# Selective-scan recurrence: the drive of the last token chunk as a matrix product, and small VectorE operations moved or reshaped

## The edit

- For the last token chunk (c = 3) no drive is made in SBUF. GpSimd multiplies the identity by a column of B (128x128, one tensor and a scalar per partition), for every state, and TensorE forms the product of a block of u with this diagonal where it transposed a drive before. ScalarE makes the other three chunks of every state. The product is an ordinary f32 matmul.
- The variance plus epsilon of the two norms, and the writing and stepping of the token numbers, move from VectorE to GpSimd, as two-tensor additions.
- The normalisation reads 1/sqrt(var) from PSUM, where a small copy puts it, as a scalar_tensor_tensor for each chunk.
- The gating of xc and the product u = dt xc become one instruction each over 128x1536 in place of three over 128x512.
- The router's bias is added by a one-row matmul; the choice of the expert works on the logits in PSUM with four fused instructions.
- Some fixed steps s move by one to three.

```diff
-            return (((2 * q, 0), (2 * q, 1), (2 * q, 2)), ((2 * q, 3), (2 * q + 1, 0), (2 * q + 1, 3)),
+            return (((2 * q, 0), (2 * q, 1), (2 * q, TC - 1)), ((2 * q, 2), (2 * q + 1, 0), (2 * q + 1, TC - 1)),
                     ((2 * q + 1, 1), (2 * q + 1, 2)))[r]
         def on_pool(n, c):
-            return n % 2 == 1 and c == TC - 1
+            return c == TC - 1
...
+            def rstd_from_moments(norm, b):
+                after(pool, norm.step, b, 2 * TC + 1)
+                pool.tensor_tensor(vare[:], mv[:, :, 1], eps[:], ALU.add).then_inc(norm.step.sem, 1)
+                after(pool, norm.step, b, 2 * TC + 2)
+                pool.tensor_tensor(rstd[:], vare[:], neg_half[:], ALU.pow).then_inc(norm.rstd.sem, 1)
+            def number_rows(b):
...
+                pool.tensor_tensor(xr[:, :, D:D + 1].bitcast(I32), token_i[:].unsqueeze(2),
+                                   no_number[:].unsqueeze(2).to_broadcast([P, TC, 1]), ALU.add).then_inc(numbered.sem, 1)
+                after(pool, numbered, b, 1)
+                pool.tensor_tensor(token_i[:], token_i[:], per_batch[:], ALU.add).then_inc(numbered.sem, 1)
...
-            def drive(b, par, n, c):
...
-                pool.tensor_tensor(dT[n % DRIVES][:, c, :], uT[par][:, c, :], bT[par][:, c, n:n + 1].to_broadcast([P, DI]),
-                                   ALU.mult).then_inc(driven_p.sem, 1)
+            def diagonal_of(par, n):
+                pool.tensor_scalar(b_diag[n % DRIVES][:], ident[:], bT[par][:, TC - 1, n:n + 1], 1.0,
+                                   ALU.mult, ALU.mult).then_inc(diagonal.sem, 1)
...
+            def normalise_from_psum(norm, b, dst, src):
+                after(dve, norm.rstd, b, 1)
+                dve.tensor_copy(psP[:, 0:TC], rstd[:]).then_inc(norm.up.sem, 1)
+                after(dve, norm.up, b, 1)
+                for c in range(TC):
+                    dve.scalar_tensor_tensor(out=dst[:, c, 0:D], in0=src[:, c, :], scalar=mv[:, c, 0:1],
+                                             in1=psP[:, c:c + 1].to_broadcast([P, D]),
+                                             op0=ALU.subtract, op1=ALU.mult).then_inc(norm.xn.sem, 1)
...
-                elif s in (76, 79, 82):
-                    dve.tensor_tensor(u[:, m, :], dt[par][:, m, :], xc[:, m, :], ALU.mult).then_inc(u_ready.sem, 1)
+                elif s == 82:
+                    dve.tensor_tensor(u[:], dt[par][:], xc[:], ALU.mult).then_inc(u_ready.sem, 1)
...
-                if s in (53, 56, 59):
-                    dve.scalar_tensor_tensor(out=xc[:, m, :], in0=work_a[:, m, :], scalar=1.0, in1=xc[:, m, :],
+                if s == 59:
+                    dve.scalar_tensor_tensor(out=xc[:], in0=work_a[:], scalar=1.0, in1=xc[:],
                                              op0=ALU.add, op1=ALU.mult).then_inc(xc_ready.sem, 1)
...
-                elif s == 113:
-                    dve.tensor_copy(xr[:, :, D:D + 1].bitcast(I32), token[:].unsqueeze(2)).then_inc(numbered.sem, 1)
-                    dve.tensor_scalar(token[:], token[:], float(T), None, ALU.add).then_inc(numbered.sem, 1)
...
-                dve.tensor_tensor(tie[:], logit[:], bc_e(top), ALU.is_equal).then_inc(route.sem, 1)
-                dve.tensor_tensor(rev[:], tie[:], falling[:].unsqueeze(1).to_broadcast([P, TC, E]), ALU.mult).then_inc(route.sem, 1)
+                for c in range(TC):
+                    dve.scalar_tensor_tensor(out=rev[:, c, :], in0=psP[:, c * E:(c + 1) * E], scalar=top[:, c:c + 1],
+                                             in1=falling[:], op0=ALU.is_equal, op1=ALU.mult).then_inc(route.sem, 1)
...
             def drive_up(b, par, v):
                 n = (2 * v + 1) // M3
-                after(pe, driven_a, b, acts_upto(n))
-                after(pe, driven_p, b, pools_upto(n))
+                after(pe, driven_a, b, (TC - 1) * (n + 1))
+                after(pe, diagonal, b, n + 1)
                 after(pe, scanned, b, v - 1)
                 for j, n, m in blocks(v):
-                    for c in range(TC):
-                        mm = pe.transpose(psD[v % 2][:, j, c * P:(c + 1) * P], dT[n % DRIVES][:, c, m * P:(m + 1) * P], ident[:])
+                    for c in range(TC - 1):
+                        pe.transpose(psD[v % 2][:, j, c * P:(c + 1) * P], dT[n % DRIVES][:, c, m * P:(m + 1) * P], ident[:])
+                    mm = pe.matmul(psD[v % 2][:, j, (TC - 1) * P:], uT[par][:, TC - 1, m * P:(m + 1) * P], b_diag[n % DRIVES][:],
+                                   start=True, stop=True)
```

More of the change, by code:

```diff
@@ L151, in tower @@
         xr = sb("xr", [P, TC, D + 1])
-        token = sb("token", [P, TC])
         token_i = sb("token_i", [P, TC], I32)
+        per_batch = sb("per_batch", [P, TC], I32)
+        eps = sb("eps", [P, TC])
+        ones_row = sb("ones_row", [1, P])
         xc = sb("xc", [P, M3, T])
@@ L170, in tower @@
         state = [sb(f"state{i}", [P, 2, T]) for i in range(STATES)]
-        dT = [sb(f"dT{i}", [P, TC, DI]) for i in range(DRIVES)]
+        dT = [sb(f"dT{i}", [P, TC - 1, DI]) for i in range(DRIVES)]
+        b_diag = [sb(f"b_diag{i}", [P, P]) for i in range(DRIVES)]
         c_ring = sb("c_ring", [P, 2 * CG, T])
@@ L303, in tower @@
         conv_tanh = sig("conv_tanh", M3)
-        xc_ready = sig("xc_ready", M3)
+        xc_ready = sig("xc_ready", 1)
         z_mm = sig("z_mm", TC)
@@ L314, in tower @@
         dt_ready = sig("dt_ready", M3)
-        u_ready = sig("u_ready", M3)
+        u_ready = sig("u_ready", 1)
         uT_mm = sig("uT_mm", M3)
@@ L323, in tower @@
         bT_ready = sig("bT_ready", 1)
-        driven_a = sig("driven_a", TC * NS - NS // 2)
-        driven_p = sig("driven_p", NS // 2)
+        driven_a = sig("driven_a", (TC - 1) * NS)
+        diagonal = sig("diagonal", NS)
         drive_ps = sig("drive_ps", UB)
@@ L398, in tower @@
         FILLS = 3
-        POOL_SETS = 14
-        DVE_SETS = DECAYS + 14
+        POOL_SETS = 15
+        DVE_SETS = DECAYS + 15
         DVE_SETS3 = 6
@@ L675, in _ @@
             pool.memset(no_number[:], 0).then_inc(pool_set.sem, 1)
-            pool.wait_ge(pool_set.sem, 9)
+            pool.memset(per_batch[:], T).then_inc(pool_set.sem, 1)
+            pool.memset(eps[:], EPS).then_inc(pool_set.sem, 1)
+            pool.wait_ge(pool_set.sem, 11)
             pool.affine_select(out=ident[:], in_=ident[:], compare_op=ALU.not_equal, fill=1.0, base=0,
@@ L742, in steps @@
                     if s < UB or nxt:
+                        mine = [n for n, c in drives_at(s) if on_pool(n, c)]
+                        if NS in mine and nxt:
+                            after(pool, bT_ready, b + 1, 1)
                         weigh(*unit_of(b, s))
[L744 to L748, removed]
+                        for n in mine:
+                            if n < NS:
+                                diagonal_of(par, n)
+                            elif nxt:
+                                diagonal_of(1 - par, n - NS)
+                    if s == 39 and nxt:
+                        rstd_from_moments(n1, b + 1)
                     if s == 40 and nxt:
-                        rstd_of(n1, b + 1, 0)
-                    if s == 41 and nxt:
                         copy_indices(b + 2)
[L753 to L756, removed]
+                    if 42 <= s < 42 + TC and nxt:
+                        gather_embedding(b + 2, s - 42)
+                    if s == 117:
+                        rstd_from_moments(n2, b)
+                    if s == 119:
+                        number_rows(b)
                     if s == UB + START - 1:
@@ L762, in _ @@
                 gather_embedding(0, c)
-            rstd_of(n1, 0, 0)
+            rstd_from_moments(n1, 0)
             copy_indices(1)
@@ L766, in _ @@
                 gather_embedding(1, c)
+            after(pool, bT_ready, 0, 1)
             for s in range(-5, 0):
@@ L769, in _ @@
                     if on_pool(n, c):
-                        drive(0, 0, n, c)
+                        diagonal_of(0, n)
             for s in range(START):
@@ L862, in prepare @@
                     act.activation(work_a[:, m, :], xc[:, m, :], ACT.Tanh).then_inc(conv_tanh.sem, 1)
-                if s in (58, 61, 90, 93):
-                    c = {58: 0, 61: 1, 90: 2, 93: 3}[s]
+                if s in (58, 61, 92, 95):
+                    c = {58: 0, 61: 1, 92: 2, 95: 3}[s]
                     after(act, z_mm, b, c + 1)
@@ L892, in prepare @@
                     act.activation(dt[par][:, m, :], psP[:], ACT.Copy).then_inc(dt_ready.sem, 1)
-                elif s in (84, 86, 88):
-                    m = (s - 84) // 2
+                elif s in (86, 88, 90):
+                    m = (s - 86) // 2
                     after(act, uT_mm, b, m + 1)
-                    after(act, driven_p, b - 1, 0)
+                    after(act, diagonal, b - 1, 0)
                     act.activation(uT[par][:, :, m * P:(m + 1) * P], psP[:].rearrange("p (c d) -> p c d", c=TC),
```

(70 more changed lines are left out.)

60 lines of the change are left out of this document (22 added, 38 removed).

## What the kernel has to compute

```python
def _layernorm(x, axis=-1, eps=1e-05):
    return (x - mean(x)) / jnp.sqrt(var(x) + eps)

# _L0_attn_ref, x is (16, 512, 192)
xc = silu(causal depthwise convolution of x_ssm, 4 taps)         # (16, 512, 384)
Bm, Cm = p[..., :64], p[..., 64:128]                            # p = xc @ xproj_w
dt = jax.nn.softplus(p[..., -1:] + dt_bias)
A = -jnp.exp(A_log)
def step(h, ins):                                               # h is (batch, 384, 64)
    xt, Bt, Ct, dtt = ins
    A_bar = jnp.exp(A * dtt[..., None])
    h = A_bar * h + dtt[..., None] * Bt[:, None, :] * xt[..., None]
    y = jnp.einsum('bn,bdn->bd', Ct, h)
    return (h, y)
y = (y + D * xc) * silu(z)
return y @ out_w

# _L0_ffn_ref, its router
route = softmax(hidden_states @ router_w + router_b)
max_prob, max_ind = max(route), argmax(route)
```

## Where the time went without the edit

| what | us |
|---|---|
| three runs, median (lowest to highest) | 7614.18 (7605.22 to 7615.9) |
| the profiled execution, its own time | 7610.66 |
| its span in the trace | 7608.9 |
| busy in the span: PE, DVE, ACT, POOL | 6074.0, 5865.2, 4770.9, 4316.3 |
| busy from 1000 to 1307 us, two neighbouring batches: PE, DVE, ACT, POOL | 246.32, 279.88, 265.57, 274.00 |
| mean granted TensorE clock | 0.899 of full speed |

### One profiled run, no edit

One profiled execution on the slowest core, in us unless ns is written; L12 is line 12 of the kernel. 1 busy time (PEld: TensorE's weight loads), 2 busy tenths in 40 slices (PEclk: granted clock), 3 DMA queues, 4 the chain that ended last, 5 costly groups with the idle time before them and its releaser, 6 DMA issues.

```text
span 7608.9 us, 112700 instructions
## 1 busy us (share of the span) xinstructions
PE 6074.0 (80%) x36676; PEld 4451.9 (59%) x36677; DVE 5865.2 (77%) x6194; ACT 4770.9 (63%) x8596; POOL 4316.3 (57%) x2424
## 2 busy tenths in 40 slices
PE   6878878778788788788787787498788888888888
PEld 4667677677677676677776776365334334334334
DVE  5998999899999989999998998222566666666666
ACT  5879889889788798798898898132122232232222
POOL 4889889889889888898898899222000000000000
PEclk9989999999899899899899899699788888888888
DMA  1111111111111111111111111311212112112112
GB/s 52 64 62 65 56 67 66 56 66 64 57 67 59 62 65 61 62 65 61 62 65 58 64 66 64 89 36 36 42 32 42 30 33 41 32 29 41 32 36 36
DMA packets 177519, 407.66 MB, mean 54 GB/s; under 512 B 18128, under 2 KB 136528, under 8 KB 144224
## 3 DMA queue, kind: packets, MB, share of 16 engines
q1 hardware_dynamic: 167200, 381.18, 17.2%
q0 software_dynamic: 9792, 20.10, 0.9%
HBM read 350.82 MB, written 50.40 MB: 53 GB/s over the span
## 4 chain that ended last, share of the span: by engine, by line
issue 49%; POOL 33%; PE 9%; ACT 5%; DVE 3%; SPq 1%; DMA 0%; POOLq 0%; DVEq 0%; ACTq 0%
POOL state L719 27%; POOL dT L727 4%; PE psW L1695 2%; ACT dT L844 2%; ACT decay L834 2%; DVE state L1077 1%; PE psY L1705 1%; PE psD L1502 1%; PE psC L1695 1%; POOL x_sorted L736 1%; PE psYT L1510 1%; POOL rows_in L704 1%; POOL rstd L691 0%; PE psB L1718 0%; SPq L571 0%
## 5 line engine op out<-in xcount | busy, mean ns | idle before, releaser
L719 POOL TENSOR_TENSOR state<-state,c_ring 128x1024 f32<-128x1024 f32 x1536 | 3633.8, 2387 | 492.3 <-DVE state L1077 486.7
L1077 DVE TENSOR_TENSOR_SCAN state<-decay,psD 128x1024 f32<-128x1024 f32 x1536 | 3423.1, 2270 | 307.2 <-PE psD L1502 216.2
L834 ACT ACTIVATE decay<-dt,a_neg 128x511 f32<-128x511 f32 x3072 | 2040.7, 715 | 616.2 <-DVE state L1077 614.7
L1502 PE MATMUL psD<-ident,dT 128*128 128x128 f32 x12288 | 1762.4, 290 | 733.9 <-DVE state L1077 717.3
L1502 PEld LDWEIGHTS psD<-ident,dT 128*128 128x128 f32 x12288 | 1478.6, 150 | 1008.5 <-DVE state L1077 769.9
L844 ACT ACTIVATE dT<-uT,bT 128x384 f32<-128x384 f32 x3584 | 1968.9, 607 | 0.0
L1510 PE MATMUL psYT<-ident,state 128*128 128x128 f32 x12288 | 1691.6, 284 | 126.6 <-POOL state L719 126.4
L1510 PEld LDWEIGHTS psYT<-ident,state 128*128 128x128 f32 x12288 | 1475.3, 148 | 164.8 <-POOL state L719 163.7
L691 POOL TENSOR_TENSOR rstd<-vare,neg_half 128x4 f32<-128x4 f32 x65 | 66.6, 1025 | 2222.8 <-DVE vare L1063 2222.8
L1006 ACT ACTIVATE pT<-psW 128x512 f32<-128x512 f32 x768 | 413.3, 598 | 304.0 <-PE psW L1796 303.5
L1020 ACT ACTIVATE th<-psW 128x512 f32<-128x512 f32 x144 | 86.0, 597 | 761.2 <-PE psW L1874 503.3
(11 more groups left out here) (266 smaller groups left out, 6098.0 us busy)
## 6 DMA issues: line engine op xcount, KB each, us to landing
c_ring<-c_dram SPq DMA_DIRECT2D x256, 1024.0 KB, 4.7
parts_dram<-parts SPq DMA_DIRECT2D x34, 576.0 KB, 3.7
qs<-parts_dram SPq DMA_DIRECT2D x102, 192.0 KB, 6.2
ks<-parts_dram SPq DMA_DIRECT2D x102, 192.0 KB, 12.1
xt_in<-x_sorted SPq DMA_DIRECT2D x72, 96.5 KB, 1.9
h_in<-h_dram SPq DMA_DIRECT2D x17, 384.0 KB, 3.4
y_in<-y_tok SPq DMA_DIRECT2D x17, 384.0 KB, 4.1
w_sb<-w SPq DMA_DIRECT2D x4, 1536.0 KB, 19.7
```

The costliest lines, as they stand in the source:

```text
L719: pool.tensor_tensor(state[v % STATES][:], state[v % STATES][:], by, ALU.mult).then_inc(weighed.sem, 1)
L834: last = act.activation(decay[v % DECAYS][:, j, 1:T], dt[par][:, m, 1:T], ACT.Exp, scale=a_neg[:, m, n:n + 1])
L1077: dve.tensor_tensor_scan(flat(state[v % STATES]), flat(decay[v % DECAYS]), flat(psD[v % 2]), 0.0, ALU.mult, ALU.add).then_inc(scanned.sem, 1)
L1502: mm = pe.transpose(psD[v % 2][:, j, c * P:(c + 1) * P], dT[n % DRIVES][:, c, m * P:(m + 1) * P], ident[:])
```

## On the chip

New time over old: 0.9648, so faster.

The changed kernel takes 7343.52 us (median of 4 runs, 7334.72 to 7354.26), the kernel before beside it 7613.1 us: a ratio of 0.9648, 95% interval 0.9631 to 0.9665, so 270 us less.

What follows compares the result with a forecast made beforehand. GpSimd and VectorE were taken to share the recurrence's bound. Per batch, 8 us of GpSimd work plus 30 us idle, less about 18 us kept, gave 20 us; times 16, 320 us: 7614 to about 7290 us, range 7180 to 7440.

Steps and rivals of the forecast that it cites:

- GpSimd bounds the recurrence and starves behind VectorE: Recurrence: GpSimd and VectorE share the bound; GpSimd's product takes 2389 ns per unit, and it idles 30 us per batch awaiting scans.
- 30 us of VectorE work per batch go: VectorE between scans: about 14 us from epsilon and token numbers, the rest from shortened norm, gating, u and router's choice.
- GpSimd saves 8 us per batch on the drive: GpSimd's drive: 32 drives of 844 ns (27 us) go; 64 diagonals of 281 ns (18 us) and additions (about 1 us) come.
- TensorE pays 0.11 to 0.16 us per unit and keeps some of the starving: TensorE's drive: two of sixteen transposes become ordinary matmuls, bringing TensorE to about 2.3 us per unit, as long as GpSimd's product.
- About 18 us per batch are kept by TensorE and the chains: Recurrence: TensorE's closeness and chains between engines keep about 18 us of the 8 us work and 30 us idle time removable.
- The way to the slower side: Drive: diagonals cost 27 us more per batch, TensorE delays scans 10 us; about 7 us per batch lost, 7730 us; slower 0.07.

## Review

### Why the prediction was right, and where it missed

The main cause: small VectorE instructions between the scans (adding epsilon, 4185 ns on the mean, and copying the token numbers, 4945 ns, for some 170 ns of work) had been held until GpSimd's run of products was over, and GpSimd, fed by the scans, then stood idle. Its idle time until a scan ends fell from 486.7 to 217.2 us, 269.5 us of the 270 us gained. With the reshaping and moving of VectorE's work alone the kernel took 7374.3 us (242 us less); with nothing but four 128x4 operations per batch moved to GpSimd, 7492.9 us (120 us less, GpSimd's wait 123 us less); and 96 such instructions added to the changed kernel, 16 us of work, cost 52 us. The other 122 of the 242 us (normalisation from PSUM, merged gating and u, router, moved steps) were not taken apart.

- **GpSimd bounds the recurrence and starves behind VectorE: held.** The product with C stayed at 2390 ns, and GpSimd's busy time too (4316.3 and 4317.1 us). Its idle time per batch was 30 us, of which the forecast's sum gives back 12 and leaves 18; 217.2 / 16 = 13.6 us are left.
- **30 us of VectorE work per batch go: too high.** VectorE's busy time fell by 5865.2 - 5508.8 = 356.4 us, 22 per batch. Adding epsilon and copying the token numbers left as forecast (213 us, 13 per batch). The gating of xc was counted as shortened and gave 1.6 us: three instructions of 2406 ns became one of 5607 ns, which still waits for GpSimd. The router's choice was counted too and gave next to nothing (105 us before, 102 after, all batches): the wait moved to instructions behind.
- **GpSimd saves 8 us per batch on the drive: this term was mis-sized.** A diagonal was put at a third of a 384-wide drive, 281 ns; it takes 405 ns on the mean. 64 of them cost 25.9 us per batch against 27.0 for 32 drives: 1 us saved, and the additions that moved to GpSimd take 0.8 of it. As a whole GpSimd's busy time did not fall.
- **TensorE pays 0.11 to 0.16 us per unit and keeps some of the starving: size just under, by the wrong working, weight too high.** Its busy time with the ordinary matmul is 261.5 us above that with a transpose in its place (which leaves B out of that chunk), 0.17 us per unit; the time differs by 23 us, 1.5 us per batch, and those two intervals touch. The forecast took one longer weight load for each product; the trace has two loads and two passes (6144 for 3072 products), each pass about 0.11 us behind the one before. That the size came near is luck.
- **About 18 us per batch are kept by TensorE and the chains.** 13.6 us stayed as GpSimd's idle time; with transposes in place of the products it is 13.1 (209.5 / 16), so little of it is TensorE's doing. The forecast had one sum for both, and put it 4 us too high, which made up for part of what the diagonals did not bring.
- **The way to the slower side** asked for diagonals as dear as the drives they replace, 842 ns each, and TensorE's matmuls holding the scans up by another 10 us. The diagonals took 405 ns. The scans do wait 6 us per batch more for drives (306.3 us in place of 216.2), but with the old drive put back, where TensorE transposes as before, they wait nearly as long (303.3), and GpSimd's idle time fell in both.

20 us per batch were forecast (7290 us), 17 came (7343.5): the 8 us of GpSimd's work are missing, and its wait for scans gave back 16.8 us (269.5 / 16) where the forecast's sum has 12 (30 - 18). The main mechanism was right and two terms of the sum were off in opposite directions, so that the total lies this near is in part luck. What the diagonals bring is small on top of the rest: without them the kernel takes 7374.3 us, 31 us more, while on the kernel before they alone bring 84 us, as the waits that they shorten are partly the same.

### What to carry to other kernels

Where VectorE and GpSimd run side by side, compare each small VectorE instruction's mean time with its shortest: a factor of twenty and more, as here (4185 ns against 169), is a wait, and its price is what the engine behind VectorE loses, not the instruction's own time. Take such instructions off (to GpSimd itself, or with an operand in PSUM) rather than make them smaller; merging three into one saves only if the one does not wait as long as the three did. Then look at the instructions behind them: in the router the wait only moved on. And size a narrower instruction by a row of its own kind, not by its share of the elements.

### What was not expected of the hardware

- A held VectorE instruction can wait past the ends of several GpSimd instructions. In the kernel before, the copy of the token numbers took up to 6361 ns and the addition of epsilon up to 7707, past two or three ends each time that GpSimd's run was long; all that were held ended with the run.
- This is no rule for every instruction. Of the 45 held gatings over 128x512 in the kernel before (680 ns at the shortest), 15 took 5.40 to 5.46 us, to the end of the run, but 30 took 0.95 to 1.12 us and went ahead of the next two-tensor instruction, which was then the one held: a drive took 1.27 to 1.30 us in place of 0.82, a product 2.81 to 2.84 in place of 2.36. The first were issued 0.54 to 0.58 us after a product had started, the others 1.81 to 1.98. Two of the others, before a drive and within a run of three products (7.47 us, where three took 6.99):

```profile
1163.39 1.10 DVE L1114 SCALAR_TENSOR_TENSOR xc<-work_a,xc 128x512 f32<-128x512 f32 x1
1163.87 1.30 POOL L727 TENSOR_TENSOR dT<-uT,bT 128x384 f32<-128x384 f32 x1
...
1166.76 7.47 POOL L719 TENSOR_TENSOR state<-state,c_ring 128x1024 f32<-128x1024 f32 x3 [1.59 <-DVE state L1077]
1170.96 1.05 DVE L1114 SCALAR_TENSOR_TENSOR xc<-work_a,xc 128x512 f32<-128x512 f32 x1
```

- A one-tensor GpSimd instruction in the run helps some and not all. In the changed kernel the gating of 128x1536 went ahead of a one-tensor diagonal in all 15 batches where it was held (the diagonal then took 1.86 us in place of 0.36); with the diagonal as a two-tensor product of the same size it came after it in 14 of 15. But with the diagonals alone put into the kernel before, six of 15 held copies waited past one diagonal, and 14 additions of epsilon took 6.1 to 7.6 us, past two. What decides when an instruction gets in stays open.
- GpSimd's 128x128 one-tensor product takes 371 ns at the median (396 as a two-tensor one), its 128x384 two-tensor product 826: a third of the elements for 45% of the time.
- Two-input VectorE instructions are not always hit: u = dt xc over 128x1536 took 1731 to 1758 ns in all 16 batches, while the gating of the same shape waited in all but the first. In all 15 batches in which GpSimd was in its runs, it was idle when u started, and then GpSimd was the one held: with u at 1174.60 us, two products that began at 1174.77 took 6.22 us, where two in a row take 4.67.
